# Head 0's query row in two signalled halves, an earlier spread of the maximum of k, and half of head 1's values inside the first job

## The diff under test

- The first half of head 0's query row goes to two banks (6 and 7, 256 columns each) and signals after each. The first score tile is written in two pieces, each waiting for its own half.
- TensorE spreads the maximum of k ahead of head 7's weight product instead of behind it.
- Head 1's value products are written to bank 2, four at a time. Tiles 4 to 7 are computed ahead of the first job; tiles 0 to 3 move into the first job, ahead of its tile 6.
- ScalarE takes the last weight copy between the first two scalings of head 0's values, changes the order of the exponentials, and scales head 1's values for tiles 4 to 7 first, then stores the query rows when it has read them, then scales tiles 0 to 3.

```diff
@@ -219,7 +219,7 @@
 
         o_ps = [banks[:, 0:3, :], banks[:, 3:6, :]]
         slot_b = bank_pair(6)
-        r0_ps = [banks[:, 2, :], banks[:, 5, :]]
+        r0_ps = [banks[:, 6:8, 0:QUARTER], banks[:, 5:6, :]]
         w_kq_ps, bias_ps = banks[:, 5, :].rearrange("p (h c) -> p h c", h=H), banks[:, 2, 0:H]
         w_first_ps = banks[:, 0, 0:2 * D]
         kt_ps, km_ps = banks[0:H, 0, 2 * P:3 * P], banks[:, 0, 3 * P:3 * P + H]
@@ -242,6 +242,9 @@
 
         def first_values(t):
             return kqv_ps[:, t // 3, t % 3, KQ:]
+
+        def second_slot(t):
+            return banks[:, 2, t % (T // 2) * P:(t % (T // 2) + 1) * P]
 
         def o_block(j, i):
             return o_ps[j % 2][:, i // 3, (i % 3) * W:(i % 3 + 1) * W]
@@ -271,6 +274,7 @@
         r_half_ready, r_col_ready = sem("r_half_ready"), sem("r_col_ready")
         r_turned, r_turned_read, r_stored = sem("r_turned"), sem("r_turned_read"), sem("r_stored")
         r0_product, w_rest_ready = sem("r0_product"), sem("w_rest_ready")
+        p_ready = sem("p_ready")
         r_loaded = [sem(f"r_loaded{i}") for i in range(R_ROWS)]
         z_ready, values_ready, v_scale_ready = sem("z_ready"), sem("values_ready"), sem("v_scale_ready")
         h0_hi_ready, h0_split = sem("h0_hi_ready"), sem("h0_split")
@@ -332,7 +336,7 @@
 
         def values_done(h, t):
             if h < 2:
-                return T * h + t + 1
+                return T * h + (t - h * T // 2) % T + 1
             return T * 2 * (h // 2) + T * (t // (T // 2)) + 2 * (t % (T // 2)) + h % 2 + 1
 
 
@@ -458,7 +462,9 @@
 
             def second_values(*tiles):
                 for t in tiles:
-                    last = pe.matmul(block(slot_b, t), block(h0_t, t), w_val[:, 1, :], start=True, stop=True)
+                    if t == 0:
+                        pe.wait_ge(values_ready, T + T // 2)
+                    last = pe.matmul(second_slot(t), block(h0_t, t), w_val[:, 1, :], start=True, stop=True)
                     if t % (T // 2) == T // 2 - 1:
                         last.then_inc(z_ready, 1)
 
@@ -481,10 +487,15 @@
                 pe.wait_ge(r_col_ready, 1)
                 if i == 1:
                     pe.wait_ge(values_ready, T)
+                per_bank = r0_ps[i].shape[2] // P
                 for t in range(T // 2):
+                    if i == t == 0:
+                        pe.wait_ge(w_rest_ready, 1)
                     column = r_col[:, 0, i * T // 2 + t:i * T // 2 + t + 1]
-                    last = pe.matmul(block(r0_ps[i], t), column.to_broadcast([P, P]), ident, start=True, stop=True)
-                last.then_inc(r0_product, 1)
+                    last = pe.matmul(block(r0_ps[i][:, t // per_bank, :], t % per_bank), column.to_broadcast([P, P]), ident,
+                                     start=True, stop=True)
+                    if t % per_bank == per_bank - 1:
+                        last.then_inc(r0_product, 1)
 
             def score_weights(part):
                 pe.wait_ge(fc_loaded[part], 16)
@@ -511,15 +522,13 @@
             other_value_weights(2, 5)
             pe.wait_ge(k_part_ready, 1)
             pe.transpose(kt_ps, k_part[:, :], ident).then_inc(k_part_turned, 1)
-            other_value_weights(5, H)
+            other_value_weights(5, H - 1)
             pe.wait_ge(k_max_ready, 1)
             pe.matmul(km_ps, k_max[:, :].to_broadcast([H, P]), ident[0:H, 0:H], start=True, stop=True).then_inc(k_max_spread, 1)
-            second_values(4, 5, 6, 7)
-            pe.wait_ge(w_rest_ready, 1)
-            second_values(0)
+            other_value_weights(H - 1, H)
+            second_values(4, 5, 6)
             spread_rows(0)
-            second_values(1, 2, 3)
-            pe.wait_ge(w_rest_ready, 2)
+            second_values(7)
 
             def turn_query_rows():
                 pe.wait_ge(r_col_ready, 2)
@@ -542,13 +551,15 @@
                     last = pe.transpose(block(h1_turn_ps[part], t - a), h1[:, t, :], ident)
                 last.then_inc(h1_turned, 1)
 
-            def attend(j, side):
+            def attend(j, side, ahead={}):
                 h, first, end = JOBS[j]
                 if j == 1:
                     pe.wait_ge(r_turned_read, 1)
                 if j >= 2:
                     pe.wait_ge(head_added, j - 1)
                 for t in range(T):
+                    for work in ahead.get(t, ()):
+                        work()
                     pe.wait_ge(values_ready, values_done(h, T - 1 if j == 1 else t))
                     if j + t == 0:
                         pe.wait_ge(first_cols_filled, 1)
@@ -559,6 +570,7 @@
                     scores = ring[:, tile_slot(j, t), :]
                     for i in range(end - first):
                         if j + t == 0 and i == 2:
+                            pe.wait_ge(w_rest_ready, 2)
                             pe.wait_ge(tile_filled, 1)
                         last = pe.matmul(o_block(j, i), block(scores, first + i), values[h % 4][:, t, :],
                                          start=(t == 0 and i % 3 == 0), stop=(t == T - 1), skip_group_check=True)
@@ -567,7 +579,8 @@
             for j in range(len(JOBS)):
                 h = JOBS[j][0]
                 if h == 0:
-                    attend(j, {4: [turn_query_rows, lambda: spread_rows(1)]} if j == 0 else {})
+                    attend(j, {4: [turn_query_rows, lambda: spread_rows(1)]} if j == 0 else {},
+                           {6: [lambda: second_values(0, 1, 2, 3)]} if j == 0 else {})
                     continue
                 if h == 4:
                     pe.wait_ge(b_out_ready, 1)
@@ -748,8 +761,6 @@
 
             act.wait_ge(w_product, 2)
             copy(w_rest[:, 0:4 * D], w_rest_ps[0]).then_inc(w_rest_ready, 1)
-            act.wait_ge(w_product, 3)
-            copy(w_rest[:, 4 * D:], w_rest_ps[1]).then_inc(w_rest_ready, 1)
 
             def query_columns(n, heads):
                 act.wait_ge(q_ready, n)
@@ -757,24 +768,30 @@
                 act.wait_ge(r_half_ready, n)
                 act.activation(r_col[:, heads, :], r_col[:, heads, :], ACT.Square, scale=HALF_C).then_inc(r_col_ready, 1)
 
-            query_columns(1, slice(0, 1))
+            act.wait_ge(q_ready, 1)
+            act.activation(r_col[:, 0:1, :], r_col[:, 0:1, :], ACT.Exp, scale=-HALF_SPAN).then_inc(r_half_ready, 1)
             act.wait_ge(k_low_ready, 1)
             act.activation(p_col[:, :, :], k_low[:, :, :], ACT.Exp, scale=HALF_SPAN).then_inc(p_half_ready, 1)
+            act.wait_ge(r_half_ready, 1)
+            act.activation(r_col[:, 0:1, :], r_col[:, 0:1, :], ACT.Square, scale=HALF_C).then_inc(r_col_ready, 1)
+            act.activation(v_col[:, :, :], k_low[:, :, :], ACT.Exp, scale=SLOPE).then_inc(pv_ready, 1)
             act.wait_ge(p_half_ready, 1)
-            act.activation(p_col[:, :, :], p_col[:, :, :], ACT.Square, scale=HALF_C)
-            act.activation(v_col[:, :, :], k_low[:, :, :], ACT.Exp, scale=SLOPE).then_inc(pv_ready, 1)
+            act.activation(p_col[:, :, :], p_col[:, :, :], ACT.Square, scale=HALF_C).then_inc(p_ready, 1)
             act.wait_ge(pv_ready, 1)
 
-            def scale_values(h):
-                for t in range(T):
-                    if h == 1 and t == 0:
-                        act.wait_ge(z_ready, 2)
+            def scale_values(h, tiles):
+                for t in tiles:
+                    if h == 1 and t % (T // 2) == 0:
+                        act.wait_ge(z_ready, 1 if t else 2)
+                    if h == 0 and t == 1:
+                        act.wait_ge(w_product, 3)
+                        copy(w_rest[:, 4 * D:], w_rest_ps[1]).then_inc(w_rest_ready, 1)
                     if h == 0 and t == 3:
                         query_columns(2, slice(1, H))
-                    if t == 0:
+                    if t == h * T // 2:
                         copy(values[h][:, :, D:W], v_col[:, :, h:h + 1])
                         act.wait_ge(v_scale_ready, 1)
-                    act.activation(values[h][:, t, 0:D], first_values(t) if h == 0 else block(slot_b, t), ACT.Copy,
+                    act.activation(values[h][:, t, 0:D], first_values(t) if h == 0 else second_slot(t), ACT.Copy,
                                    scale=v_scale[:, t, h:h + 1]).then_inc(values_ready, 1)
 
             def scale_pair(k):
@@ -795,9 +812,10 @@
                 act.wait_ge(r_turned_read, 1)
                 act.dma_start(r_dram.rearrange("h (t n) -> (h t) n", t=T), r_turned_sb[:, :]).then_inc(r_stored, 16)
 
-            scale_values(0)
+            scale_values(0, range(T))
+            scale_values(1, range(T // 2, T))
             store_query_rows()
-            scale_values(1)
+            scale_values(1, range(T // 2))
             copy(h0_hi, h0_t[:, :]).then_inc(h0_hi_ready, 1)
             for k in range(-1, H - 2):
                 if k >= 0:
@@ -1024,9 +1042,9 @@
                 h, first, end = JOBS[j]
                 cols = slice(first * P, end * P)
```

(27 more changed lines are left out.)

## The computation

```python
h = relu(layernorm(x))                       # x: (8, 1024, 128), one graph on each core
feat_proj = (h @ fc_w + fc_b).reshape(bs, n, HEADS, dim).transpose(0, 2, 1, 3)   # 8 heads
q = feat_proj @ q_w + q_b
k = feat_proj @ k_w + k_b
logits = q + swapaxes(k, -1, -2)
masked = leaky_relu(logits + (1.0 - adj[:, None]) * NEG, negative_slope=0.01)
attn = softmax(masked, axis=-1)
out = (attn @ feat_proj).transpose(0, 2, 1, 3).reshape(bs, n, HEADS * dim)
x = x + sigmoid(out @ fp_w + fp_b + h)
# a second layer (convolution, distance kernel, gates) follows and is not touched
```

## Baseline

| what | value |
|---|---|
| measured time, 3 runs | 200.97, 201.28, 201.63 us (median 201.28) |
| profiled execution, slowest core (core 6) | span 199.5 us; no separate time of this execution is on the page |
| spans of the 8 cores | 198.5 to 199.5 us (core 0 199.2, core 2 198.5) |
| TensorE matmul busy | 193.5 us (97%) |
| VectorE busy | 171.3 us (86%) |
| ScalarE busy | 70.6 us (35%) |
| chain that ended last | PE 93%, DMA 4%, SPq 1% |
| granted TensorE clock, by core | 0.995 to 1.000 |

### One profiled run, no edit

How to read it: one execution, slowest core, us unless ns; L and a number is a source line. 1 busy time by engine, 2 the same in 40 slices (tenths; PEclk the granted TensorE clock), 3 DMA queues, 4 the chain that set the end, 5 groups by cost and what they waited for, 6 DMA issues and landing times.

```text
span 199.5 us, 3893 instructions; the slowest of 8 cores (198.5 to 199.5 us)
## 1 busy us (share of the span) xinstructions
PE 193.5 (97%) x1559; PEld 186.4 (93%) x1559; DVE 171.3 (86%) x343; ACT 70.6 (35%) x161; POOL 13.3 (7%) x23
## 2 busy tenths in 40 slices
PE   7899999999999999999999999999999999999992
PEld 7899899999999999999999999999999899887892
DVE  0936599999999999999999997867788799999585
ACT  2508290400400304140040040003755894963441
POOL 1150000400000000000000042001111000000000
PEclk9999999999999999999999999999999999999999
DMA  5999449404030120300400000000120011000003
GB/s 149 234 325 333 156 78 335 180 3 105 0 108 0 57 52 0 108 0 0 110 0 0 3 0 0 3 0 0 24 33 14 8 20 15 3 0 0 0 0 105
DMA packets 8304, 12.78 MB, mean 64 GB/s; under 512 B 5152, under 2 KB 5984, under 8 KB 7648
## 3 DMA queue, kind: packets, MB, share of 16 engines
q1 hardware_dynamic: 8064, 12.26, 20.9%
q10 hardware_dynamic: 224, 0.30, 0.4%
HBM read 11.47 MB, written 0.56 MB: 60 GB/s over the span
## 4 chain that ended last, share of the span: by engine, by line
PE 93%; DMA 4%; SPq 1%; issue 0%; DVE 0%; ACT 0%
PE banks L563 58%; PE banks L611 9%; PE banks L663 5%; PE banks L681 4%; DMA fc_t<-in_fc_t 4%; PE banks L725 2%; PE banks L652 2%; PE banks L474 1%; PE banks L475 1%; PE banks L476 1%; PE banks L455 1%; PE banks L461 1%; PE banks L486 1%; PE banks L588 1%; PE banks L581 1%; PE banks L449 1%
## 5 line engine op out<-in xcount | busy, mean ns | idle before, releaser
L563 PE MATMUL banks<-values,ring 128*128 128x129 f32 x1024 | 116.2, 275 | 0.1
L563 PEld LDWEIGHTS banks<-values,ring 128*128 128x128 f32 x1024 | 115.2, 192 | 0.3 <-issue 0.2
L1042 DVE SCALAR_TENSOR_TENSOR ring<-r_row,p_col,adj_t 128x1024 f32<-128x1024 f32 (+2 forms) x72 | 70.6, 1043 | 3.7 <-PE banks L563 3.5
L789 ACT ACTIVATE values<-banks,v_scale 128x128 f32<-128x128 f32 x48 | 13.0, 381 | 31.3 <-PE banks L476 31.3
L1065 DVE SCALAR_TENSOR_TENSOR y<-banks,rden,y 128x128 f32<-128x128 f32 x64 | 17.6, 343 | 0.4
L1042 DVE SCALAR_TENSOR_TENSOR ring<-banks,p_col,adj_t 128x512 f32<-128x512 f32 (+1 forms) x17 | 10.9, 712 | 2.7 <-DMA adj_t<-in_adj_t 2.2
L731 ACT ACTIVATE values<-v_col 128x8 f32<-128x8 f32 x8 | 1.4, 212 | 32.7 <-PE banks L476 32.1
L1166 DVE TENSOR_TENSOR ring<-ring,adj_t 128x1024 f32<-128x1024 f32 x8 | 9.8, 1220 | 0.5 <-ACT ring L909 0.5
L731 ACT ACTIVATE kern_hi_tiles<-ring 128x1024 fp32r<-128x1024 f32 x8 | 8.5, 1060 | 4.3 <-DVE ring L1166 4.2
L1175 DVE TENSOR_TENSOR kern_lo_tiles<-ring,kern_hi_tiles 128x1024 fp32r<-128x1024 f32 x8 | 9.8, 1220 | 0.0
L611 PE MATMUL banks<-conv_hi 128*128 128x256 f32 (+1 forms) x34 | 8.4, 285 | 0.0
(11 more groups left out here) (218 smaller groups left out, 270.1 us busy)
## 6 DMA issues: line engine op xcount, KB each, us to landing
adj_t<-in_adj_t SPq DMA_DIRECT2D x4, 1024.0 KB, 14.4
r_row<-r_rows SPq DMA_DIRECT2D x7, 512.0 KB, 4.9
layer<-in_raw SPq DMA_DIRECT2D x1, 1472.0 KB, 11.1
fc_t<-in_fc_t SPq DMA_DIRECT2D x2, 256.0 KB, 6.3
out_t<-ring SPq DMA_DIRECT2D x4, 128.0 KB, 1.8
fp<-in_fp SPq DMA_DIRECT2D x1, 384.0 KB, 8.6
late<-in_late SPq DMA_DIRECT2D x1, 368.0 KB, 11.6
ring<-x_blocks SPq DMA_DIRECT2D x16, 20.0 KB, 1.9
```

The lines of the kernel that those rows point to most:

```text
L563: last = pe.matmul(o_block(j, i), block(scores, first + i), values[h % 4][:, t, :], start=(t == 0 and i % 3 == 0), stop=(t == T - 1), skip ...
L789: act.activation(values[h % 4][:, t, 0:D], slot_b[:, (2 * i + h % 2) * D:(2 * i + h % 2 + 1) * D], ACT.Copy, scale=v_scale[:, t, h:h + 1]) ...
L1042: last = dve.scalar_tensor_tensor(out=ring[:, tile_slot(j, t), span], in0=rows[:, span.start - cols.start:span.stop - cols.start], scalar= ...
```

## Measured

Change in run time: +0.38%.

The kernel after took 202.17 us (median of 6 runs, lowest 201.77; 201.99 us for the four that the ratio counts), the kernel before 201.14 us (median of 6, lowest 200.97). The ratio is 1.0038 with a 95% interval of 1.0023 to 1.0053, about 0.76 us slower. Two of the six runs, at 231 us with a lower TensorE clock on one die, are left out of the ratio, as such runs are further down, where a few runs of 202.8 to 203.3 us with one core at a clock of 0.987 to 0.992 still count and widen the intervals. The profiled execution of after took 202.05 us; its spans by core are 198.9 to 200.3 us, and core 1 is the slowest.

What follows compares the result with a forecast made beforehand. TensorE bounds the kernel from 11.5 us to the end, except in the first job, where it can catch up with the adjacency. 201.28 + 0.7 = 202.0 us, between +0.9 (slowest core) and +0.3 (others); range 201.2 to 202.5.

Steps and rivals of the forecast that it cites:

- The products cost 0.9 us at their new place: Ahead of tile 6 in the first job: the four value products come back where no idle time is left, costing 0.9 us.
- The third adjacency transfer, not TensorE, sets when the block ahead of tile 4 starts on the slowest core: Core 6, first job: tile 4 waits for that transfer, ready at about 22.63 us; TensorE starts the block at 22.78 as before.
- TensorE would stand about 1.2 us in front of tile 4 in place of 0.28: Core 6, ahead of tile 4: TensorE only stands longer, about 1.2 us in place of 0.28.
- Tile 0 can start up to 0.9 us earlier: Start of first job: eight records leave the front of tile 0, up to 0.9 us, less any wait for the query column.
- Core 2, with its earlier third transfer, would win 0.6 us and pay 0.9: Core 2, tile 4 ready at 20.94, TensorE there at 21.60: 0.6 us won, 0.9 paid, +0.3 us.
- With the adjacency early the time would be as before or less: Strongest way to not slower: third transfer early on all cores, TensorE keeps nearly the whole lead; 201.2 us, or 200.8.
- Behind it TensorE is continuous, so core 6 ends 0.9 us later: Core 6, behind the products ahead of tile 6: TensorE has no gaps, so the core ends 0.9 us later.

## Looking back

### Why the prediction was right, and where a step missed

The forecast was 202.0 us, slower by about 0.7 us; the kernel took 202.17 us, 1.0038 of before. The main cause of the loss: four of head 1's value products moved to a place ahead of tile 6 of the first job, where TensorE has no idle time, and cost 0.89 us there, while the lead ahead of the job, 0.64 us, ended on the slowest core as waiting for the third adjacency transfer. The forecast named both halves of this, and had the size and the source of the lead wrong.

- **The products cost 0.9 us at their new place: right.** They take 0.89 us ahead of tile 6, from 26.21 us (26.1 was forecast), with no idle time before them. Moved alone in the kernel before, they made the path from the turn of the query rows to the end 0.88 us longer (175.05 against 174.17 us). Put ahead of tile 4, into TensorE's idle time, in the otherwise unchanged kernel after, they left that path 0.84 us shorter, and the time was 0.9981 of before (interval 0.9953 to 1.0009).
- **The third adjacency transfer, not TensorE, sets when the block ahead of tile 4 starts on the slowest core: right.** VectorE could begin tile 4 at 21.93 us before and at 22.08 us after, and TensorE began that block at 22.78 and 22.93 us. With the adjacency in half transfers, the columns of the first job first, the idle time ahead of that block was gone in both kernels. The forecast looked at the third transfer alone; on two other cores the earlier tiles also met the second one, with 1.05 and 0.68 us of idle time ahead of tile 2.
- **TensorE would stand about 1.2 us in front of tile 4 in place of 0.28: wrong in size.** It stood 0.62 us. Tile 0 began only 0.20 us earlier, at 18.34 in place of 18.54 us: of the lead of 0.64 us, 0.44 us went because this core began its weight products later in that execution (14.04 against 13.60 us). Tile 4 came 0.15 us later. The size didn't matter, as the transfer sets the start of the block either way.
- **"Tile 0 can start up to 0.9 us earlier", for want of the four products: wrong.** The lead is 0.64 us (4.30 against 4.94 us after the first weight product of heads 2 to 7), and it doesn't come from taking the products away: that alone left tile 0 at 4.96 us, with TensorE idle 0.74 us until VectorE had made the tile. The lead appeared with the halves of the query row, the earlier spread of the maximum of k and ScalarE's new order beside it, which bring VectorE's first tile earlier. The forecast had said that these give nothing. That holds for the end of a core that waits for the adjacency, but without them there is no lead where a core doesn't. Which of the three gives how much was not separated.
- **Core 2, with its earlier third transfer, would win 0.6 us and pay 0.9: right in kind, too large in sum.** It won 0.50 us up to the turn (8.34 against 8.84 us after its first weight product) and took 0.59 us more behind it, +0.09 us in place of +0.3. The 0.59 us is the 0.9 us of the products less a stall of 0.30 us on VectorE that the kernel after lost (last point).
- **With the adjacency early the time would be as before or less: even, but not for the reason given.** Against the kernel before as it was, the kernel after with half transfers is level on the path of the median core (182.99 against 183.02 us), because it has lost that stall of 0.30 us. With half transfers in both kernels, both without the stall, the change won 0.64 us up to tile 4 and paid 0.9 us behind it, 0.29 us of loss (182.99 against 182.70 us). The measured times of these two, 201.03 and 200.97 us, are too close to show it. So on the slowest core two thirds of the products' cost is a lead that the adjacency took, and one third is there even when the adjacency is early.
- **"Behind it TensorE is continuous, so core 6 ends 0.9 us later": missed by 0.3 us.** VectorE stood still for 0.30 us at one addition of the second layer on all 8 cores before, and TensorE waited for its result; after, the stall was gone. So the path behind the turn grew by 0.58 us and not by 0.89. The stall belongs to VectorE's instruction stream: it stayed when only TensorE's program changed, though TensorE came 0.9 us later, and it vanished when VectorE's program had eight more waits on events long past, or the waits of the half transfers.

The sum on the slowest core of the two traces: 0.15 us for a third transfer that landed later in that execution, 0.9 us for the products, 0.3 us given back by the stall, together 0.77 us (22.78 to 22.93 us for the turn, 174.11 to 174.73 us behind it). That is near the measured 0.76 us, but it compares one execution of each kernel, and the 0.15 us is chance of these two. The forecast reached 0.7 us with an average between a core with 0.9 and one with 0.3 us, though the slowest core alone makes the time, and without the 0.3 us that the stall gave back. So part of the closeness is luck.

### What to carry to other kernels

Work moved off a stretch pays only up to the next arrival that it doesn't control, and costs in full where it lands, unless it lands in idle time: here four products cost 0.9 us ahead of tile 6; ahead of tile 4, where TensorE was about to wait on six of eight cores, the end of the slowest core came 0.57 us earlier and the time was that of before (ratio 0.9981, interval 0.9953 to 1.0009). Before counting the length of removed work as a lead, follow the chain into the next step: the first tile waited for VectorE, not for TensorE's queue. When the sum of the terms misses by some tenths, compare the two traces all the way to the end, as a changed instruction stream can move a stall far behind the edit.

### What the runs showed of the hardware

VectorE had a 0.30 us pause with no wait behind it, at a fixed instruction and on every core, and small additions of waits 130 us earlier in its program removed it. One transfer of 8 KB (the 8 GB/s of the view below, over its 1 us) on the instruction queue moves with it. On core 6 of the kernel before it falls between 154 and 155 us, shortly after the pause, which ended at 153.86; on core 1 of the kernel after it falls between 151 and 152 us, ahead of that place. It is so on all eight cores: within 2 us behind the pause in the two kernels that have it (the kernel before, and the one with the products moved alone), and between 148 and 152 us in the five that don't. The view of the DMA queues, before, core 6, 154 to 155 us:

```profile
DMA packets 1, 0.01 MB, mean 8 GB/s; under 512 B 0, under 2 KB 0, under 8 KB 0
## 3 DMA queue, kind: packets, MB, share of 16 engines
q14 instruction: 1, 0.01, 3.2%
```

The transfer comes after the pause, so the pause isn't a wait for that transfer. That both mark the same cut in the instruction stream is argued, not shown. The Trainium skill, "Runtime: NRT & Kernel Launch", section "Instruction fetch mechanics", says that an engine's instructions are fetched in blocks while it runs and that the cost of crossing into the next block is mostly hidden. If this pause is such a crossing, it is one that was not hidden: 0.30 us on VectorE, and 0.3 us of the kernel's end.

The landing of the third adjacency transfer differs by core and execution: VectorE began tile 4 between 20.24 and 21.93 us before and between 20.60 and 22.08 us after. In both traces the slowest core is the one with the latest third transfer, and also the one whose TensorE began its weight products last (13.60 and 14.04 us), so a gain ahead of tile 4 on the other cores doesn't show in the time.
